# Turning the first layer's probabilities on VectorE in 32x32 blocks and by on-chip transfers, instead of on TensorE

## The diff under test

In all batches but the first, TensorE no longer turns A and ScalarE no longer copies it. VectorE turns each 32x32 block in place of its own row of blocks and writes it to a new tile A_blocks, whose free order is block, token, head. When all four groups of heads are turned, the SyncE queue issues 16 transfers from SBUF to SBUF, each of 32 partitions by 512 contiguous elements (64 KB), that put each block at its place in A_T. For this A_T has tokens outside and heads inside: the elements of one head, which stood next to each other, are now 16 elements (64 bytes) apart, for the column sums on VectorE, for the writing of v, and for both operands of the gram product. Column sums and gram wait for all 16 transfers. Batch 0 is still turned on TensorE, into the new layout. The half slots of all stages in the four tables of the main loop are set anew; the tables for the head and the tail are unchanged.

```diff
-        A, A_T = sb("A", HEADS, P), sb("A_T", HEADS, P + DH)
+        A, A_T, A_blocks = sb("A", HEADS, P), sb("A_T", P + DH, HEADS), sb("A_blocks", 4, 4 * P)
...
         def turned_group(g):
-            return A_T[:, GROUP * g:GROUP * (g + 1), 0:P]
+            return A_T[:, 0:P, GROUP * g:GROUP * (g + 1)].rearrange("p t h -> p h t")
...
         PE_AT = {
-            "core.Av_turned": (5,), "before.x_T": (9,), "before.qkv": (11,), "before.scores": (21,),
-            "before.A_T": (46, 48, 54, 55,), "before.colsum_T": (66,), "before.scale": (72,),
-            "before.gram": (72, 73, 74, 76, 78, 79,), "finish.u_E": (1, 6, 9, 21,), "finish.u_turned": (4, 8, 18,),
+            "core.Av_turned": (4,), "before.x_T": (10,), "before.qkv": (14,), "before.scores": (21,),
+            "before.colsum_T": (68,), "before.scale": (72,), "before.gram": (73, 74, 75, 76, 77, 79,),
+            "finish.u_E": (1, 6, 9, 21,), "finish.u_turned": (3, 8, 11,), "finish.out": (24,), "finish.xn_T": (32,),
...
         ACT_AT = {
-            "before.exp": (28, 34, 40, 42,), "before.A_T": (43, 53, 54, 58,), "finish.u_E": (0, 3, 11,),
+            "before.exp": (27, 33, 39, 42,), "finish.u_E": (2, 5, 8,), "finish.xn_T": (31,), "finish.gate_exp": (38,),
...
         DVE_AT = {
-            "before.inverse_sum": (33, 35, 48, 49,), "before.colsum": (49, 53, 59, 62,), "before.colmax": (67,),
+            "before.inverse_sum": (31, 33, 45, 46,), "before.turn": (46, 47, 48, 49,),
+            "before.colsum": (59, 60, 62, 63,), "before.colmax": (68,), "before.scale": (70,),
...
+            def move_A_blocks(p):
+                turned, moved = A_blocks, A_T[:, 0:P, :].rearrange("p (a t) h -> p a (t h)", a=4)
+                sp.wait_ge(A_blocks_turned, GROUPS * p)
+                for a in range(4):
+                    for k in range(4):
+                        sp.dma_start(moved[32 * k:32 * k + 32, a, :], turned[32 * a:32 * a + 32, k, :]).then_inc(A_blocks_moved, 16)
...
                 spread_combine(c - 1)
+                if has_turn:
+                    move_A_blocks(c + 1)
                 if has_store:
                     store(c - 2)
...
             def gram(p, t, first):
                 if t == 0:
-                    pe.wait_ge(A_T_copied, GROUPS * p + GROUPS)
+                    if first:
+                        pe.wait_ge(A_T_copied, GROUPS)
+                    else:
+                        pe.wait_ge(A_blocks_moved, 256 * p)
...
-                    last = mm(gram_bank(t, first)[:, (P + DH) * i:(P + DH) * (i + 1)], A_T[:, n, 0:P], A_T[:, n, :], start=True, stop=True)
+                    last = mm(gram_bank(t, first)[:, (P + DH) * i:(P + DH) * (i + 1)], A_T[:, 0:P, n], A_T[:, :, n], start=True, stop=True)
...
-                if h in at["before.A_T"]:
-                    transpose_A(p, at["before.A_T"].index(h), first)
+                if first and h in at["before.A_T"]:
+                    transpose_A_first(at["before.A_T"].index(h))
...
-                    v.tensor_tensor(A_T[:, :, P:P + DH], by(pre_bank[1][:, 2 * P:3 * P], DH), by(field("bv0"), DH), ALU.add).then_inc(v0_copied, 1)
+                    v.tensor_tensor(A_T[:, P:P + DH, :].rearrange("p d h -> p h d"), by(pre_bank[1][:, 2 * P:3 * P], DH), by(field("bv0"), DH), ALU.add).then_inc(v0_copied, 1)
...
+                if not first and h in at["before.turn"]:
+                    g = at["before.turn"].index(h)
+                    dve.wait_ge(A_ready, GROUPS * p + g + 1)
+                    blocks = A_blocks[:, :, :].rearrange("p b (t h) -> p h b t", h=HEADS)[:, GROUP * g:GROUP * (g + 1), :, :]
+                    v.transpose(out=blocks, in_=group(A, g).rearrange("p h (b t) -> p h b t", t=32)).then_inc(A_blocks_turned, 1)
                 if h in at["before.colsum"]:
                     g = at["before.colsum"].index(h)
-                    dve.wait_ge(A_T_copied, GROUPS * p + g + 1)
+                    if first:
+                        dve.wait_ge(A_T_copied, g + 1)
+                    else:
+                        dve.wait_ge(A_blocks_moved, 256 * p)
                     v.tensor_reduce(of_group(colsum, g), turned_group(g), AX.X, ALU.add).then_inc(colsum_ready, 1)
```

More of the change, by code:

```diff
@@ L143, in build @@
         rinv0_ready, A_ready = sem("rinv0_ready"), sem("A_ready")
+        A_blocks_turned, A_blocks_moved = sem("A_blocks_turned"), sem("A_blocks_moved")
         A_T_ready, A_T_copied, colsum_ready = sem("A_T_ready"), sem("A_T_copied"), sem("colsum_ready")
@@ L308, in core_bank_free @@
             return (F_ready if before_phase == 0 else E_copied), n
-        def before_bank(g, first):
-            return spare[g] if first else pre_bank[g % 2]
         def layer_bank(layer, end):
@@ L334, in build @@
         PE_AT = {
-            "core.Av_turned": (5,), "before.x_T": (9,), "before.qkv": (11,), "before.scores": (21,),
-            "before.A_T": (46, 48, 54, 55,), "before.colsum_T": (66,), "before.scale": (72,),
-            "before.gram": (72, 73, 74, 76, 78, 79,), "finish.u_E": (1, 6, 9, 21,), "finish.u_turned": (4, 8, 18,),
-            "finish.out": (24,), "finish.xn_T": (32,), "finish.logits": (37,), "finish.up_gate": (39, 50,),
-            "finish.up_linear": (44, 66,), "finish.up_shared": (68,), "finish.down": (75,), "second.x_T": (4,),
@@ L340, in build @@
-            "second.qkv": (5,), "second.scores": (9,), "second.P_T": (33, 40, 45, 48,), "second.P_v": (51,),
-            "second.out": (53,), "second.xn_T": (59,), "second.logits": (62,), "second.up": (62, 67, 68,),
-            "second.down": (71, 72, 73,),
+            "core.Av_turned": (4,), "before.x_T": (10,), "before.qkv": (14,), "before.scores": (21,),
+            "before.colsum_T": (68,), "before.scale": (72,), "before.gram": (73, 74, 75, 76, 77, 79,),
+            "finish.u_E": (1, 6, 9, 21,), "finish.u_turned": (3, 8, 11,), "finish.out": (24,), "finish.xn_T": (32,),
@@ L343, in build @@
+            "finish.logits": (35,), "finish.up_gate": (39, 46,), "finish.up_linear": (42, 61,),
+            "finish.up_shared": (67,), "finish.down": (78,), "second.x_T": (4,), "second.qkv": (6,),
+            "second.scores": (9,), "second.P_T": (33, 42, 43, 48,), "second.P_v": (50,), "second.out": (51,),
+            "second.xn_T": (57,), "second.logits": (58,), "second.up": (58, 60, 61,), "second.down": (71, 72, 75,),
         }
         ACT_AT = {
-            "core.AvT": (4,), "core.Av_kept": (51,), "before.x_T": (7,), "before.q_k": (15,),
@@ L346, in build @@
-            "before.exp": (28, 34, 40, 42,), "before.A_T": (43, 53, 54, 58,), "finish.u_E": (0, 3, 11,),
-            "finish.xn_T": (30,), "finish.gate_exp": (40,), "finish.tanh": (40, 54, 70,), "second.x_T": (3,),
-            "second.k": (3,), "second.exp": (12, 19, 22, 23,), "second.P_T": (37, 43, 47, 48,), "second.P_v": (51,),
-            "second.xn_T": (59,), "second.gate_exp": (60,), "second.relu": (63, 66, 67,),
+            "core.AvT": (7,), "core.Av_kept": (71,), "before.x_T": (8,), "before.q_k": (13,),
@@ L350, in build @@
+            "before.exp": (27, 33, 39, 42,), "finish.u_E": (2, 5, 8,), "finish.xn_T": (31,), "finish.gate_exp": (38,),
+            "finish.tanh": (39, 47, 68,), "second.x_T": (4,), "second.k": (4,), "second.exp": (12, 19, 21, 23,),
+            "second.P_T": (42, 43, 44, 49,), "second.P_v": (50,), "second.xn_T": (55,), "second.gate_exp": (55,),
+            "second.relu": (57, 60, 63,),
         }
         DVE_AT = {
-            "before.norm_stats": (1,), "before.v": (13,), "before.max": (22, 30, 32, 33,),
@@ L358, in build @@
-            "second.copy": (10, 12, 15, 16,), "second.max": (12, 15, 16, 17,),
-            "second.inverse_sum": (17, 18, 24, 43,), "second.x3": (51,), "second.logits": (63,), "second.gate": (63,),
-            "second.hidden": (64, 65, 66,), "second.weigh": (72, 73,), "second.sum": (77,), "second.x4": (78,),
+            "before.norm_stats": (0,), "before.v": (9,), "before.max": (22, 25, 26, 27,),
+            "before.inverse_sum": (31, 33, 45, 46,), "before.turn": (46, 47, 48, 49,),
+            "before.colsum": (59, 60, 62, 63,), "before.colmax": (68,), "before.scale": (70,),
@@ new lines, in build @@
+            "before.E_first": (70, 71, 75, 76, 77, 78,), "finish.u_turned": (1, 4, 12,), "finish.X": (22,),
+            "finish.x1": (24,), "finish.logits": (33,), "finish.swish": (43, 53, 70,), "finish.linear": (44, 58,),
+            "finish.linear_shared": (72,), "finish.gate_groups": (43,), "finish.gate_experts": (45,),
+            "finish.x2": (78,), "second.norm_stats": (0,), "second.q_v": (2,), "second.copy": (5, 6, 14, 16,),
+            "second.max": (9, 15, 16, 17,), "second.inverse_sum": (18, 19, 24, 32,), "second.x3": (50,),
@@ L361, in build @@
+            "second.logits": (58,), "second.gate": (58,), "second.hidden": (58, 65, 66,), "second.weigh": (69, 70,),
+            "second.sum": (76,), "second.x4": (76,),
         }
         POOL_AT = {
```

(23 more changed lines are left out.)

## What the kernel has to compute

```python
kernel_2 = softmax(einsum('bhnd,bhmd->bhnm', Q_l, K_l), axis=-1)      # A
# kernel_1 and kernel_3 have the same values here
def _iterative_inv(mat, n_iter=6):
    scale = 1.0 / max(sum(K, axis=-2), axis=-1)      # one number for each head
    V = scale * swapaxes(K, -1, -2)
    for _ in range(n_iter):
        KV = K @ V
        V = 0.25 * V @ (13.0 * I - KV @ (15.0 * I - KV @ (7.0 * I - KV)))
    return V
X = kernel_1 @ _iterative_inv(kernel_2) @ (kernel_3 @ v)
x = x + X.transpose(0, 2, 1, 3).reshape(B, L, H * D) @ Wo + bo
```

## Baseline

| | |
|---|---|
| median of 3 runs | 1100.2 us (1099.97 to 1100.48) |
| profiled execution, its own time | 1100.16 us |
| its span in the profile | 1098.4 us |
| mean granted TensorE clock | 0.994 of full |
| busy: TensorE, VectorE, ScalarE, GpSimd | 98%, 73%, 63%, 31% |
| chain that ended last, TensorE's share | 94% |
| share of the DMA engines' time, hardware queue | 5.6% |
| a load of 64 KB from issue to landing, median | 1.8 us |
| a load of 256 KB (combine_spread), median | 3.8 us |

### Profiler output for the unedited kernel

One profiled execution on the slowest core, in us unless ns is written; L12 is line 12 of the kernel. 1 busy time (PEld: TensorE's weight loads), 2 busy tenths in 40 slices (PEclk: granted clock), 3 DMA queues, 4 the chain that ended last, 5 costly groups with the idle time before them and its releaser, 6 DMA issues.

```text
span 1098.4 us, 30597 instructions
## 1 busy us (share of the span) xinstructions
PE 1072.9 (98%) x11070; PEld 1014.5 (92%) x11070; DVE 806.0 (73%) x2401; ACT 691.3 (63%) x2148; POOL 345.2 (31%) x523
## 2 busy tenths in 40 slices
PE   7999999999999999999999999999999999999896
PEld 6999999899999989999998999999899998999685
DVE  3466678687877868788787777868777786876674
ACT  3757494774938567493856749486583947647433
POOL 3212332432433243242423323242332324313332
PEclk9999999999999999999999999999999999999998
DMA  4000000000000000000000000000000000000000
GB/s 158 8 4 10 21 13 21 14 21 12 20 2 10 19 13 19 12 10 13 10 19 13 19 6 7 21 10 19 13 19 5 8 25 5 19 9 21 4 4 3
DMA packets 31916, 18.15 MB, mean 17 GB/s; under 512 B 6016, under 2 KB 31616, under 8 KB 31744
## 3 DMA queue, kind: packets, MB, share of 16 engines
q1 hardware_dynamic: 31872, 17.56, 5.6%
HBM read 16.38 MB, written 1.17 MB: 16 GB/s over the span
## 4 chain that ended last, share of the span: by engine, by line
PE 94%; DVE 3%; ACT 1%; POOL 1%; issue 0%; DMA 0%; POOLq 0%; DVEq 0%; ACTq 0%
PE core_bank L602 27%; PE core_bank L604 26%; PE layer_bank L614 7%; PE pre_bank L678 5%; PE layer_bank L868 3%; PE layer_bank L855 3%; PE layer_bank L756 3%; PE layer_bank L743 3%; PE layer_bank L837 3%; PE layer_bank L764 2%; PE pre_bank L654 2%; PE layer_bank L643 2%; PE pre_bank L824 1%; ACT A L940 1%; PE core_bank L901 1%
## 5 line engine op out<-in xcount | busy, mean ns | idle before, releaser
L604 PE MATMUL core_bank<-F,EE 128*128 128x128 f32 x2560 | 338.5, 276 | 0.6 <-DVE F L1055 0.6
L604 PEld LDWEIGHTS core_bank<-F,EE 128*128 128x128 f32 x2560 | 312.7, 192 | 1.7 <-DVE F L1055 0.8
L602 PE MATMUL core_bank<-E_work 128*128 128x128 f32 x2048 | 272.6, 278 | 0.0
L602 PEld LDWEIGHTS core_bank<-E_work 128*128 128x128 f32 x2048 | 248.8, 192 | 14.7 <-issue 14.3
L930 ACT ACTIVATE EE<-core_bank 128x512 f32<-128x512 f32 x320 | 192.5, 618 | 51.0 <-PE core_bank L602 48.0
L1055 DVE SCALAR_TENSOR_TENSOR F<-E_work,core_bank 128x512 f32<-128x512 f32 x256 | 171.3, 675 | 70.3 <-ACT EE L930 68.3
L934 ACT ACTIVATE E_work<-core_bank 128x512 f32<-128x512 f32 x256 | 153.0, 616 | 21.4 <-PE core_bank L604 19.3
L934 ACT ACTIVATE E_last<-core_bank 128x512 f32<-128x512 f32 x64 | 38.2, 597 | 130.3 <-PE core_bank L604 130.1
L1377 POOL TENSOR_TENSOR A<-A,rinv 128x512 f32<-128x512 f32 x64 | 65.9, 1040 | 157.1 <-DVE rinv L1084 157.1
L940 ACT ACTIVATE P<-S,negmax 128x128 f32<-128x128 f32 x240 | 92.7, 391 | 4.8 <-DVE negmax L1296 4.8
L1111 DVE SCALAR_TENSOR_TENSOR E_first<-pre_bank,neg_scale,packed 128x128 f32<-128x128 f32 x244 | 71.4, 345 | 18.0 <-PE pre_bank L678 16.1
(11 more groups left out here) (267 smaller groups left out, 2140.0 us busy)
## 6 DMA issues: line engine op xcount, KB each, us to landing
combine_spread<-combine_dram SPq DMA_DIRECT2D x30, 256.0 KB, 3.8
packed<-weights_dram SPq DMA_DIRECT2D x1, 3577.0 KB, 11.9
x_pre<-x_dram SPq DMA_DIRECT2D x16, 64.0 KB, 1.8
ctxT_pre<-ctxT_dram SPq DMA_DIRECT2D x16, 64.0 KB, 1.8
x_post<-x_dram SPq DMA_DIRECT2D x16, 64.0 KB, 1.8
ctxT_post<-ctxT_dram SPq DMA_DIRECT2D x15, 64.0 KB, 1.8
combine_dram<-combineT SPq DMA_DIRECT2D x60, 2.0 KB, 1.4
out_dram<-x SPq DMA_DIRECT2D x15, 64.0 KB, 1.6
```

The costliest lines, as they stand in the source:

```text
L602: last = mm(out, src[:, hd, :], src[:, hd, :], start=True, stop=True)
L604: last = mm(out, EE[:, hd, :], F[:, hd, :], start=True, stop=True)
```

## A guess before measuring

It took TensorE, busy 98% of the span and 94% of its chain of waits, as the bound. From 1100 us, less 26 for spared turns, plus 38 for the strided gram product, it summed to 1112 us, range 1071 to 1146.

## Timing with the edit

Run time went up by 15.6%.

The kernel after takes 1271.86 us (median of 4 runs, 1270.28 to 1274.43) against 1100.16 us: a ratio of 1.156, 95% interval 1.154 to 1.158. That is 172 us more, and 126 us above the upper end of the prediction's range, 1146 us.

What follows compares the result with a forecast made beforehand.

Steps and rivals of the forecast that it cites:

- the transfers: Sixteen 64 KB moves into A_T: a load that size lands in 1.8 us, about eight half slots are free; no wait, nothing added.
- spared turns on TensorE: TensorE between core products: 16 turns of a 128x128 tile gone in 15 batches, 240 at 0.11 us each, 26 us saved.
- strided gram product: A·[Aᵀ, v] on TensorE reads both operands at 64 bytes between elements: 80 ns more for each of 480 instructions, 38 us.
- turns on VectorE: VectorE turns 60 groups of 128x512, estimated 0.7 to 1.0 us each; with 27% of the span idle, no wait expected.
- I expect no wait: Between last turn and first column sum: neither VectorE's turns nor the sixteen transfers would make anything wait.
- a strided VectorE row: VectorE's strided read, 1024 elements in 1926 ns, about 1.85 ns an element; carried to TensorE's gram product as some 1.5 ns.
- The strongest way to the other side: Gram product: TensorE reads strided fp32 at contiguous pace, the whole 26 us is kept, 1074 us; faster overall given 0.42.

## Review

### Why the prediction was wrong: the transfers, which it priced at nothing

The prediction said slower, but only narrowly, and from a sum of 12 us for a change that cost 172. Its terms were: spared turns on TensorE -26 us, strided gram product +38 us, turns on VectorE and transfers nothing, the new half slots not mentioned; 1112 us, not above 1146. Measured were 1271.9 us against 1100.2. The direction came out right; with the two large terms at +38 and nothing this owes something to luck.

**The main cause: the transfers are issued one after the other, and TensorE waits for them.** This is the largest of four costs, narrowly ahead of the stride. Sixteen transfers take the queue 10.07 us in one batch, 0.59 us for each issue. The prediction took the 1.8 us in which one load of 64 KB lands, as if sixteen went side by side, and set it against about eight half slots of room between the last turn and the first column sum. The step that failed is this one: "I expect no wait" from the transfers. The last of them lands 11.5 us after the last turn. The room was 8.4 us, measured with 12 of the 16 transfers left out (the tables have ten half slots there, not eight); it would have held one landing, but not sixteen issues. The rest follows in one chain of waits: four column sums of 0.94 us each start when the last transfer has landed, and TensorE waits for them, 68.9 us over 15 batches. Then its granted clock stands at 0.50, 1.2 GHz, for some 3 us behind most of the batches; in the one looked at, TensorE had been busy 1.89 of the 5 us before. With only 4 of the 16 transfers kept, the issue took 2.47 us, the wait fell to 14.9 us and the time by 74 us, to 1197.7; where the gram product was contiguous as well, the same step was worth 80 us. The Trainium skill ("DMA: Bandwidth & Descriptors", "Issuing engines are not separate DMA queues") calls the time that it takes a sequencer to start a DMA "usually small relative to the DMA itself". For a single transfer the trace agrees in part, 0.59 of the 2.0 us to landing; but sixteen in one queue took 10.07 us, five times the landing of one.

**The strided gram product: mechanism right, size too small.** The gram product now reads both operands with 64 bytes between elements. The prediction put 1.5 ns an element down for it, from a strided VectorE row, and 38 us in all. Measured, a gram instruction takes 242 ns from start to start against 117 with contiguous operands, 125 ns more where 80 were put down, for 512 instructions (the sum also left out the 32 of batch 0): 64 us. With the layout alone changed in the kernel before, the time rose by 75 us to 1175.2; with contiguous operands in the kernel after it fell by 58 us, and by 63.5 us where three quarters of the transfers were gone as well. The VectorE row would have come nearer if taken as it stood: its pace is 1926 ns for 1024 elements, 1.88 ns each (the prediction has 1.85), and 242 ns for 136 columns are 1.78 ns a column. The rounding down to 1.5 had no row behind it. That the two engines come so close may be chance: the VectorE row has steps of 512 bytes, the gram product steps of 64. The Trainium skill ("Advanced Engine Details and Errata", "SBUF Cachelines") says that a different 16-byte line with each access costs speed; these runs agree, at about twice the time for TensorE. In the kernel after the weight loads are longer (300 against 191 ns) and so are the products (420 against 282 ns); what each operand costs by itself no run shows.

**VectorE's added work: not free.** The prediction expected no wait from VectorE's turns, as it has 27% of the span idle. But four turns of 1.03 us stand close behind one another behind the softmax, and four column sums, each now 998 instead of 674 ns, in a row behind the transfers. In both stretches TensorE waits for VectorE: for the column sums, and for F, the operand of the core's second product in each step. Cutting the turns to a quarter and reading contiguous data in the column sums, with few transfers and a contiguous gram product, took 33 us off, 1134.3 to 1101.1, and TensorE's waits for the two fell from 28 to 3 us. The average idle time of an engine says nothing about such a stretch.

**The new half slots: not considered.** In the kernel before they alone cost 23 us (1123.1 us). TensorE's wait for the second layer's turned probabilities grew from 0.5 to 13.0 us in total; the other 10 us are not explained. The prediction did not mention the new tables and so put them at nothing.

**The spared turns: priced from the rows, never seen as a gain.** 240 x 0.11 us = 26 us. No run takes the turns away and changes nothing else. The nearest pair has the new half slots in both kernels: with A turned on TensorE 1123.1 us, with lightened turns on VectorE, four transfers and a contiguous gram product in their place 1101.1 us. That is 22 us, so the 26 us are borne out to some 4 us. The same numbers account for the whole way back: from 1271.9 by fewer transfers to 1197.7, by a contiguous gram product to 1134.3, by less work on VectorE to 1101.1, and the remaining 27 us to 1074 are the 23 of the new slots and these 4.

The strongest way to the other side that was named, TensorE reading with a stride at no cost and 1074 us for the whole, did not happen: the stride cost 64 us on TensorE alone.

### What to carry to other kernels

Price a burst of transfers by issue time times count in the queue's rows, not by the landing time of one, and add the consumers that can only start when the last has landed. Here sixteen issues of 0.59 us gave 10.07 us. A layout that is chosen for the transfers' sake is paid by every reader and writer: with 64 bytes between fp32 elements the gram product on TensorE, the column sums on VectorE and ScalarE's copies took 1.5 to 2.1 times as long, and the one on the bottleneck engine was paid nearly in full (64 us by its instructions, 58 to 75 us in time). To take 1.8 us of work a batch off a saturated engine is worth little if the replacement has a serial chain that is longer than the room in the schedule.

### What the runs showed of the hardware

- An SBUF to SBUF transfer of 64 KB (32 partitions of 2 KB) held the SyncE queue for 0.56 to 0.80 us, median 0.59, while loads of 64 KB from HBM held it for a median of 0.33 to 0.37 us (single ones up to 0.58). What makes the difference is not shown.
- fp32 with 64 bytes between elements against contiguous: TensorE product of 128x128 by 128x136, 242 against 117 ns an instruction (two instructions a product); VectorE sum over 128x512, 998 to 1020 against 674 ns; ScalarE copy into a strided 128x512, 1052 against 600 ns.
- Behind a wait of 3.93 us TensorE's granted clock was 0.50 for about 3 us; the mean over the run was 0.965 against 0.994 before.
- A VectorE turn of 128x512 in 32x32 blocks with a strided output took 1032 ns, one of 128x128 took 384 ns.
